# Householder products of the last two row blocks in float32 instead of three bf16 parts

## The chip, the core and the metric

The kernel runs on one core of a Trainium2 chip. The metric is device time in microseconds (us) of one launch of the whole program. TensorE (PE in the profile) multiplies matrices, with a row of its own for the loads of its stationary operand (PEld); VectorE (DVE), ScalarE (ACT) and GpSimd (POOL) do the element-wise work and small reductions. The engines run their own instruction streams and meet only at semaphores.

## The reference

Four graph layers follow each other, each with a residual and a layer norm. The change lies inside the third, which needs the eigenvectors of a normalised 512x512 Laplacian:

```python
def _L2_gnn_ref(features, A, W1, b1, W2, b2):
    deg = jnp.sum(A, axis=0) + jnp.sum(A, axis=1) - jnp.diagonal(A)
    d_inv_sqrt = jnp.where(deg > 0, jax.lax.rsqrt(deg), 0.0)
    L = jnp.diag(deg) - A
    L_norm = d_inv_sqrt[:, None] * L * d_inv_sqrt[None, :]
    _, U = jnp.linalg.eigh(L_norm)
    agg = jnp.einsum('mn,bnd->bmd', U.T, features)
    h = jax.nn.relu(agg @ W1 + b1)
    out = h @ W2 + b2
    return jnp.einsum('nm,bmd->bnd', U, out)
```

The kernel gets them in the classical way: it first reduces the symmetric matrix to a tridiagonal one with Householder reflections, then finds eigenvalues and vectors of that. Only the reduction (the function `tridiagonal`) is touched.

## The kernel before, in words

The matrix A (512x512, float32) lies in four blocks of 128 rows (`C` = 4). The reduction takes 510 reflections ("steps", one per row of A) in 16 panels of 32 (`NB`); step j of a panel works on `row = base + j`. As rows are finished, the blocks left shrink: `c0` is the first block still needed and `n = C - c0` the number left, 4 in panels 0 to 3, 3 in panels 4 to 7, 2 in panels 8 to 11, 1 in panels 12 to 15.

Within a panel A itself is not changed. Each step does, for its new column x:

1. `norm` (L554 where n is 1 or 2): TensorE sums the squares of x, ScalarE takes the root (L659), and VectorE makes from it a chain of small scalars and the reflection vector v (L381 to L397).
2. `products`: TensorE multiplies A by x. Where n is above 1, A and x are split in three bf16 parts each, whose sum is the float32 value. For each pair of blocks (r, c), three matmuls (one for each part of A, L573) have the three parts of x as their three moving columns; with n = 2 that is 2 x 2 x 3 = 12 matmuls of 3 columns. Where n is 1, a single float32 matmul of A by x does it (L605).
3. `coefs` (L562): TensorE sums over partitions the products of x with the earlier v and w of the panel (`x_on_pairs_sum`, made by VectorE in L466 and L471 and, for the newest pairs, by ScalarE in L675). VectorE turns the coefficients into a correction (`prod_x`, `corr_ae`, L375 to L411). This stands in TensorE's program between the first and the second half of the products.
4. When the products are there, VectorE multiplies them by v (L414), sums them up to y (L416, L425) and the terms of the dot product of v and y (L418 `pp_sum`); TensorE sums that over partitions (L611 `totals`), and VectorE makes the next column x with it (L449). Then step j+1 begins with the norm of x.
5. The bf16 parts of the new x: ScalarE rounds it (L671 `x_parts`), GpSimd makes the two rests (L541 to L543) and signals `parts_ready`, for which the products wait.

At a panel's end A gets the change of 32 reflections: two transposes (L621), a matmul per block (L625), and VectorE adds (L494). Then A is split anew for the next panel (`casts` on ScalarE, L642 and L645; `split` on VectorE, L353 and L356), and the first products wait for that. Where n is 1 there is no split.

The order of all work is written by hand; `dve_did` counts VectorE's instructions and `pos` holds the count at a named one.

Of the kernel before, what the change touches and what calls it, by code (L numbers as in the profile page):

```python
# [7 lines left out]
ALU = mybir.AluOpType  # L8
ACT = mybir.ActivationFunctionType
AX = mybir.AxisListType  # L10
ds = bass.ds

P = 128
# [198 lines left out]
def tridiagonal(nc, k):  # L212
# [11 lines left out]
    with ExitStack() as ctx:  # L224
# [79 lines left out]
        def _(dve):  # L304
# [40 lines left out]
            def split(p, c0):  # L345

                if c0 == C - 1:
                    return
                o = c0 * P
                n_casts = sum(2 * (C - pc0) for pp, _, _, pc0 in panels if pp < p and pc0 < C - 1)  # L350
                for i, r in enumerate(range(c0, C)):
# [9 lines left out]
            def step(j, row, c0, last):  # L361
# [47 lines left out]
                if n > 1:  # L409
                    after("ae", row)  # L410
                    mark(dve.tensor_tensor(v_y_ae[:, :, c0:C, PARTS], corr_ae[:, :, c0:C],  # L411
                                           v[:, c0:C].unsqueeze(1).broadcast_to([P, 2, n]), ALU.mult), "v_corr_ae")
                    dve.wait_ge(product_ready, row + 1)
                    mark(dve.tensor_tensor(v_y_ae[:, 0, c0:C, 0:PARTS], product[:, c0:C, :],  # L414
                                           v[:, c0:C].unsqueeze(2).broadcast_to([P, n, PARTS]), ALU.mult), "v_y")
                    mark(dve.tensor_reduce(y[:, c0:C], product[:, c0:C, :], AX.X, ALU.add), "y_base")  # L416
                    after("v_y")
                    mark(dve.tensor_reduce(pp_sum[:], v_y_ae[:, :, c0:C, :].rearrange("p t c i -> p t (c i)"), AX.X, ALU.add),  # L418
                         "pp", row)
                else:  # L420
                    dve.wait_ge(product_ready, row + 1)
                    mark(dve.tensor_tensor(corr, product[:, c0, 0:1], corr, ALU.add), "pp", row)
                if n > 1:
                    after("y_base")
                    mark(dve.tensor_tensor(y[:, c0:C], y[:, c0:C], corr, ALU.add), "whole", row)  # L425
                    whole = y[:, c0:C]
# [48 lines left out]
            for p, base, steps, c0 in panels:  # L475
# [8 lines left out]
                dve.tensor_copy(vw_t[0:4 * steps, o:N], change[0:4 * steps, 0, o:N]).then_inc(sides_ready, 1)  # L484
                if c0 < C - 1:
                    dve.wait_ge(parts_ready, base + steps)
# [25 lines left out]
        def _(pool):  # L512
# [9 lines left out]
            for p, base, steps, c0 in panels:  # L522
# [3 lines left out]
                for j in range(steps):  # L526
# [11 lines left out]
                    pool.tensor_tensor(side[:, c0:C], side[:, c0:C], whole, ALU.add).then_inc(side_ready, 1)  # L538
                    if n > 1:
                        pool.wait_ge(x0_ready, row + 1)  # L540
# [6 lines left out]
        def _(pe):  # L547
# [31 lines left out]
            for p, base, steps, c0 in panels:  # L579
                n = C - c0  # L580
                for j in range(steps):
# [12 lines left out]
                    if j == 0:  # L594
                        pe.wait_ge(dve_did, pos["split", p] if n > 1 else pos["changed", p, C - 1])
                    if n > 1:
                        if row:
# [6 lines left out]
                    else:  # L604
                        pe.matmul(product[:, c0, 0:1], A[:, c0, c0 * P:N], vwv[:, c0, x_slot, 1:2],  # L605
                                  start=True, stop=True).then_inc(product_ready, 1)
                        if j:
                            coefs(row, j)
# [25 lines left out]
        def _(act):  # L634
            def casts(p, c0, where):
                if c0 == C - 1:
                    return
# [11 lines left out]
            for p, base, steps, c0 in panels:  # L649
                n = C - c0  # L650
                casts(p, c0, None)
                for j in range(steps):
                    row = base + j
                    if j == 0:
                        if n == 1:
                            act.wait_ge(dve_did, pos["changed", p, C - 1])
# [9 lines left out]
                    if j + 1 < steps:  # L666
                        act.wait_ge(dve_did, pos["ae_old" if j else "ae", row])
                        act.copy(prod_e[:, c0:C, 0], A[:, c0:C, row + 2]).then_inc(column_ready, 1)
                    if n > 1:
                        act.wait_ge(dve_did, pos["x", row + 1])  # L670
# [1552 lines left out]
```

## Time and profile before

| | |
|---|---|
| median of 3 runs | 4685.79 us (4685.65 to 4686.28) |
| time of the profiled execution | 4684.37 us |
| its span, first to last instruction | 4682.6 us |
| VectorE busy | 3723.7 us, 80% |
| TensorE matmuls busy, weight loads busy | 3243.1 us (69%), 2287.7 us (49%) |
| ScalarE, GpSimd busy | 1335.7 us (29%), 951.9 us (20%) |
| mean granted clock of TensorE | 0.696 of full |

In rows of the profile "PE" is a matmul and "PEld" its weight load, "x4" counts instructions merged in one row, and 128x2 is partitions by elements. A float32 matmul of the program appears as two records (x2), a bf16 one as one. In brackets stands how long the engine was idle before the row and who released it. Ends of matmuls are modelled by the profiler.

### The profile page before, as it was taken

The numbers are of one execution on the slowest core, as the hardware profiler recorded it, in microseconds if no ns is written. First come the engines' busy times: TensorE is split into PE (matmuls) and PEld (weight loads), VectorE is DVE, ScalarE is ACT, GpSimd is POOL, SyncE is SP. The second block draws the span as 40 slices with busy tenths as digits, with TensorE's granted clock in tenths as the row PEclk, the third lists the DMA queues.
The fourth block names the chain that finished last, engine by engine and source line by source line (L and its number), as shares of the span: only waits on it lengthen the run. The fifth ranks groups of instructions, "written<-read, shape, count | busy, mean of one in ns | idle before, by whom it ended". The sixth has DMA issues, their size and how long they took to land. (4 is left out here: it accounts for less than half of the span.)

```text
span 4682.6 us, 77138 instructions
## 1 busy us (share of the span) xinstructions
PE 3243.1 (69%) x21375; PEld 2287.7 (49%) x21375; DVE 3723.7 (80%) x20826; ACT 1335.7 (29%) x4374; POOL 951.9 (20%) x3459
## 2 busy tenths in 40 slices
PE   4677676666666666666658667677956999757764
PEld 4666665555555555566643233332223666523522
DVE  6888898888877777777789999999997995343476
ACT  2333323333333333333324255444431111011000
POOL 2232232223233333222210024322310000000000
PEclk9955555555555555555559889898977999889856
DMA  2000000000000000000000000000000000000001
GB/s 74 2 2 2 2 2 2 1 2 2 2 1 1 1 1 1 1 1 1 1 1 1 1 1 1 1 1 1 1 1 1 1 1 1 0 0 0 0 0 36
DMA packets 14192, 17.63 MB, mean 4 GB/s; under 512 B 408, under 2 KB 10047, under 8 KB 13759
## 3 DMA queue, kind: packets, MB, share of 16 engines
q1 hardware_dynamic: 13758, 12.67, 1.0%
q8 instruction: 173, 2.83, 0.3%
q14 instruction: 261, 2.13, 0.2%
HBM read 8.47 MB, written 4.19 MB: 3 GB/s over the span
## 5 line engine op out<-in xcount | busy, mean ns | idle before, releaser
L611 PE MATMUL totals<-pp_sum,ones 128*128 128x2 f32 x768 | 225.4, 363 | 473.0 <-DVE pp_sum L418 473.0
L1128 DVE SCALAR_TENSOR_TENSOR lanes<-lanes,rows,poly 128x60 f32<-128x60 f32 x2048 | 482.0, 281 | 8.2 <-DVE poly L1147 0.5
L1136 DVE SCALAR_TENSOR_TENSOR poly<-poly,off,lanes 128x60 f32<-128x60 f32 x2048 | 477.2, 270 | 0.0
L573 PEld LDWEIGHTS product<-x_parts,A_parts 128*128 128x128 bf16 x11136 | 435.4, 111 | 56.9 <-DVE A_parts L356 42.6
L573 PE MATMUL product<-x_parts,A_parts 128*128 128x3 bf16 x11136 | 420.8, 168 | 42.9 <-DVE A_parts L356 41.6
L611 PEld LDWEIGHTS totals<-pp_sum,ones 128*128 128x128 f32 x768 | 192.3, 311 | 505.7 <-DVE pp_sum L418 505.7
L532 POOL TENSOR_SCALAR x_scaled<-vwv,sc 128x4 f32<-128x4 f32 (+3 forms) x510 | 175.7, 344 | 1063.2 <-DVE prod_x L375 508.8
L899 PE MATMUL gate_ps<-h_sb,u 128*128 128x512 f32 (+1 forms) x504 | 324.3, 755 | 18.3 <-ACT gate L1016 18.3
L662 ACT ACTIVATE vwv<-v,sc 128x8 f32<-128x8 f32 (+3 forms) x510 | 152.3, 299 | 582.3 <-DVE sc L397 557.1
L562 PE MATMUL coef<-x_on_pairs_sum,ones 128*128 128x4 f32 (+30 forms) x988 | 305.9, 403 | 1.1 <-DVE x_on_pairs_sum L471 0.2
L566 PE MATMUL row_e<-vwv,first 128*128 128x2 f32 (+28 forms) x924 | 282.5, 396 | 0.0
L1034 ACT ACTIVATE signs<-poly 128x1080 bf16<-128x1080 f32 x128 | 141.1, 1102 | 437.4 <-ACTq L65 437.4
L562 PEld LDWEIGHTS coef<-x_on_pairs_sum,ones 128*128 128x128 f32 x988 | 253.4, 317 | 3.5 <-issue 0.7
L566 PEld LDWEIGHTS row_e<-vwv,first 128*128 128x128 f32 x924 | 251.9, 332 | 0.0
L671 ACT CAST x_parts<-vwv 128x4 bf16<-128x4 f32 (+2 forms) x384 | 77.4, 201 | 570.7 <-DVE vwv L449 570.7
L551 PE MATMUL totals<-xx_sum,ones 128*128 128x2 f32 x512 | 148.0, 359 | 121.7 <-DVE xx_sum L458 88.7
L675 ACT ACTIVATE x_on_pairs_sum<-vwv,first 128x4 f32<-128x4 f32 (+1 forms) x494 | 147.0, 298 | 281.6 <-DVE vwv L461 281.6
L935 PE MATMUL both_signs<-signs,identb 128*128 128x480 bf16 x256 | 102.9, 402 | 167.1 <-PEq L65 167.0
L554 PE MATMUL change<-vwv 128*128 128x2 f32 x764 | 201.9, 357 | 8.6 <-DVE sc L452 8.2
L551 PEld LDWEIGHTS totals<-xx_sum,ones 128*128 128x128 f32 x512 | 128.1, 309 | 157.0 <-DVE xx_sum L458 119.3
L554 PEld LDWEIGHTS change<-vwv 128*128 128x128 f32 x764 | 182.8, 319 | 28.6 <-issue 9.7
L449 DVE SCALAR_TENSOR_TENSOR vwv<-x_scaled,totals,y_scaled 128x4 f32<-128x4 f32 (+3 forms) x510 | 116.1, 228 | 96.4 <-PE totals L611 45.6
(498 smaller groups left out, 8210.4 us busy)
## 6 DMA issues: line engine op xcount, KB each, us to landing
out_dram<-x_sb SPq DMA_DIRECT2D x4, 1024.0 KB, 7.3
adj_sb<-adj_dram SPq DMA_DIRECT2D x1, 1024.0 KB, 5.3
alpha<-L_gnn_alpha_train_dram SPq DMA_DIRECT2D x1, 256.0 KB
w<-L_gnn_Wg_dram SPq DMA_DIRECT2D x2, 64.0 KB
w<-L_gnn_W_dram SPq DMA_DIRECT2D x2, 64.0 KB
edge_row<-L_gnn_src_dram SPq DMA_DIRECT2D x1, 128.0 KB
edge_row<-L_gnn_dst_dram SPq DMA_DIRECT2D x1, 128.0 KB
x_sb<-x_dram SPq DMA_DIRECT2D x4, 0.5 KB, 10.7
```

The lines of the kernel that those rows point to most:

```text
L532: link(pool.tensor_scalar(x_scaled[:, c0:C], x, tau, inv_nb, ALU.mult, ALU.mult))
L551: pe.matmul(norm_of(n), k.ones[:], xx_sum[:], start=True, stop=True).then_inc(norm_ready, 1)
L554: last = pe.matmul(norm_of(n), vwv[:, c, j % 2, 1:2].broadcast_to([P, P]), vwv[:, c, j % 2, 1:3], start=(c == c0), stop=(c == C - 1))
L562: pe.matmul(coef[:, 0:used], k.ones[:], on_pairs_sum[:, 0:used], start=True, stop=True).then_inc(coef_ready, 1)
L566: pe.matmul(row_e[:, 0:2 * count].rearrange("p (j t) -> p j t", t=2), first[:, c, row:row + 1].broadcast_to([P, P]), vwv[:, c, 2:2 + count ...
L573: last = pe.matmul(product[:, r, 0:PARTS], parts[:, i, c, r * P:(r + 1) * P], x_parts[:, c, :], start=(c == c0 and i == 0), stop=(c == C - ...
L611: pe.matmul(totals[:, 0:2], k.ones[:], pp_sum[:], start=True, stop=True).then_inc(dot_ready, 1)
L662: act.activation(vwv[:, c0:C, 2 + j, 0:3:2], v[:, c0:C].unsqueeze(2).broadcast_to([P, n, 2]), ACT.Copy, scale=tau).then_inc(vt_ready, 1)
L675: act.activation(on_pairs_sum[:, 2 * j + 2:2 * j + 2 + 2 * new].rearrange("p (j t) -> p j t", t=2), vwv[:, c, 3 + j - new:3 + j, 1:3], ACT ...
L899: last = pe.matmul(here.rearrange("p (b w) -> p b w", w=u.nw), wih_t[:, w + g, :], windows(u), start=True, stop=(u.t == 0))
L1128: pair(dve.scalar_tensor_tensor(out=term[:, way, :], in0=flat, scalar=rows[:, way, row:row + 1], in1=poly[:, b, way, s + 1, :], op0=ALU.su ...
L1136: pair(dve.scalar_tensor_tensor(out=poly[:, b, way, s + 2, :], in0=poly[:, b, way, s, :], scalar=off2[:, way, row:row + 1], in1=term[:, wa ...
```

## The change

In the stage with two blocks left (panels 8 to 11, 128 steps) A and x are no longer split. There are no casts and no `split` at the panel's start, no rounding on ScalarE and no three GpSimd operations in a step. The product becomes four float32 matmuls of one moving column (two row blocks times two column blocks, accumulated), and on TensorE `coefs` now stands ahead of all of them. On VectorE the product has one column, so that y comes of one addition instead of a reduction and an addition, and `pp` sums 4 terms instead of 8 for each of its two outputs.

```diff
--- before.py
+++ after.py
@@ -344,10 +344,10 @@
 
             def split(p, c0):
 
-                if c0 == C - 1:
+                if c0 >= C - 2:
                     return
                 o = c0 * P
-                n_casts = sum(2 * (C - pc0) for pp, _, _, pc0 in panels if pp < p and pc0 < C - 1)
+                n_casts = sum(2 * (C - pc0) for pp, _, _, pc0 in panels if pp < p and pc0 < C - 2)
                 for i, r in enumerate(range(c0, C)):
                     dve.wait_ge(cast_ready, n_casts + i + 1)
                     mark(dve.tensor_tensor(rest[:, r, o:N], A[:, r, o:N], parts[:, 0, r, o:N], ALU.subtract), "rest", p, r)
@@ -411,18 +411,24 @@
                     mark(dve.tensor_tensor(v_y_ae[:, :, c0:C, PARTS], corr_ae[:, :, c0:C],
                                            v[:, c0:C].unsqueeze(1).broadcast_to([P, 2, n]), ALU.mult), "v_corr_ae")
                     dve.wait_ge(product_ready, row + 1)
-                    mark(dve.tensor_tensor(v_y_ae[:, 0, c0:C, 0:PARTS], product[:, c0:C, :],
-                                           v[:, c0:C].unsqueeze(2).broadcast_to([P, n, PARTS]), ALU.mult), "v_y")
-                    mark(dve.tensor_reduce(y[:, c0:C], product[:, c0:C, :], AX.X, ALU.add), "y_base")
+                    if n > 2:
+                        mark(dve.tensor_tensor(v_y_ae[:, 0, c0:C, 0:PARTS], product[:, c0:C, :],
+                                               v[:, c0:C].unsqueeze(2).broadcast_to([P, n, PARTS]), ALU.mult), "v_y")
+                        mark(dve.tensor_reduce(y[:, c0:C], product[:, c0:C, :], AX.X, ALU.add), "y_base")
+                        terms = v_y_ae[:, :, c0:C, :]
+                    else:
+                        mark(dve.tensor_tensor(v_y_ae[:, 0, c0:C, 0], product[:, c0:C, 0], v[:, c0:C], ALU.mult), "v_y")
+                        mark(dve.tensor_tensor(y[:, c0:C], product[:, c0:C, 0], corr, ALU.add), "whole", row)
+                        terms = v_y_ae[:, :, c0:C, 0:PARTS + 1:PARTS]
                     after("v_y")
-                    mark(dve.tensor_reduce(pp_sum[:], v_y_ae[:, :, c0:C, :].rearrange("p t c i -> p t (c i)"), AX.X, ALU.add),
-                         "pp", row)
+                    mark(dve.tensor_reduce(pp_sum[:], terms, AX.XY, ALU.add), "pp", row)
                 else:
                     dve.wait_ge(product_ready, row + 1)
                     mark(dve.tensor_tensor(corr, product[:, c0, 0:1], corr, ALU.add), "pp", row)
                 if n > 1:
-                    after("y_base")
-                    mark(dve.tensor_tensor(y[:, c0:C], y[:, c0:C], corr, ALU.add), "whole", row)
+                    if n > 2:
+                        after("y_base")
+                        mark(dve.tensor_tensor(y[:, c0:C], y[:, c0:C], corr, ALU.add), "whole", row)
                     whole = y[:, c0:C]
                 else:
                     whole = corr
@@ -482,7 +488,7 @@
                 dve.wait_ge(turned_ready, p + 1)
                 dve.wait_ge(half_ready, base + steps)
                 dve.tensor_copy(vw_t[0:4 * steps, o:N], change[0:4 * steps, 0, o:N]).then_inc(sides_ready, 1)
-                if c0 < C - 1:
+                if c0 < C - 2:
                     dve.wait_ge(parts_ready, base + steps)
                 after_all()
                 dve.sem_clear(dve_did)
@@ -536,7 +542,7 @@
                     link(pool.tensor_tensor(side[:, c0:C], corr_ae[:, 1, c0:C], nb.broadcast_to([P, n]), ALU.mult))
                     pool.wait_ge(dve_did, pos["whole", row])
                     pool.tensor_tensor(side[:, c0:C], side[:, c0:C], whole, ALU.add).then_inc(side_ready, 1)
-                    if n > 1:
+                    if n > 2:
                         pool.wait_ge(x0_ready, row + 1)
                         link.start(pool.tensor_tensor(x_parts[:, c0:C, 1], x_next, x_parts[:, c0:C, 0], ALU.subtract))
                         link(pool.tensor_tensor(x_rest[:, c0:C], x_next, x_parts[:, c0:C, 0], ALU.subtract))
@@ -592,8 +598,8 @@
                         pe.wait_ge(dve_did, pos["x" if n <= 2 else "xx", row])
                     norm(j, c0)
                     if j == 0:
-                        pe.wait_ge(dve_did, pos["split", p] if n > 1 else pos["changed", p, C - 1])
-                    if n > 1:
+                        pe.wait_ge(dve_did, pos["split", p] if n > 2 else pos["changed", p, C - 1])
+                    if n > 2:
                         if row:
                             pe.wait_ge(parts_ready, row)
                         middle = c0 + n // 2
@@ -602,9 +608,14 @@
                             coefs(row, j)
                         products(c0, range(middle, C)).then_inc(product_ready, 1)
                     else:
-                        pe.matmul(product[:, c0, 0:1], A[:, c0, c0 * P:N], vwv[:, c0, x_slot, 1:2],
-                                  start=True, stop=True).then_inc(product_ready, 1)
-                        if j:
+                        if j and n == 2:
+                            coefs(row, j)
+                        for r in range(c0, C):
+                            for c in range(c0, C):
+                                last = pe.matmul(product[:, r, 0:1], A[:, c, r * P:(r + 1) * P], vwv[:, c, x_slot, 1:2],
+                                                 start=(c == c0), stop=(c == C - 1))
+                        last.then_inc(product_ready, 1)
+                        if j and n == 1:
                             coefs(row, j)
                     if n > 1:
                         pe.wait_ge(dve_did, pos["pp", row])
@@ -633,7 +644,7 @@
         @block.scalar
         def _(act):
             def casts(p, c0, where):
-                if c0 == C - 1:
+                if c0 >= C - 2:
                     return
                 o = c0 * P
                 for r in range(c0, C):
@@ -652,7 +663,7 @@
                 for j in range(steps):
                     row = base + j
                     if j == 0:
-                        if n == 1:
+                        if n <= 2:
                             act.wait_ge(dve_did, pos["changed", p, C - 1])
                         act.copy(prod_e[:, c0:C, 0], A[:, c0:C, row + 1]).then_inc(column_ready, 1)
                     act.wait_ge(norm_ready, row + 1)
@@ -666,7 +677,7 @@
                     if j + 1 < steps:
                         act.wait_ge(dve_did, pos["ae_old" if j else "ae", row])
                         act.copy(prod_e[:, c0:C, 0], A[:, c0:C, row + 2]).then_inc(column_ready, 1)
-                    if n > 1:
+                    if n > 2:
                         act.wait_ge(dve_did, pos["x", row + 1])
                         act.copy(x_parts[:, c0:C, 0], vwv[:, c0:C, 1 - j % 2, 1]).then_inc(x0_ready, 1)
                     if j + 1 < steps:
```

TensorE, first steps of panel 8 (the first with two blocks left), before: rows from the first product on. The names are the product of A and x, the dot product (`totals`), the norm (`change<-vwv`), the coefficients, and the row that serves the step after (`row_e`).

```order
L573 MATMUL product<-x_parts,A_parts 128x3 x12
L611 MATMUL totals<-pp_sum,ones 128x2
L554 MATMUL change<-vwv 128x2 x2
L573 MATMUL product<-x_parts,A_parts 128x3 x6
L562 MATMUL coef<-x_on_pairs_sum,ones 128x4
L573 MATMUL product<-x_parts,A_parts 128x3 x6
L611 MATMUL totals<-pp_sum,ones 128x2
L566 MATMUL row_e<-vwv,first 128x2
```

The same place in the changed kernel:

```order
L615 MATMUL product<-vwv,A 128x1 x4
L622 MATMUL totals<-pp_sum,ones 128x2
L560 MATMUL change<-vwv 128x2 x2
L568 MATMUL coef<-x_on_pairs_sum,ones 128x4
L615 MATMUL product<-vwv,A 128x1 x4
L622 MATMUL totals<-pp_sum,ones 128x2
L572 MATMUL row_e<-vwv,first 128x2
```

The coefficients moved ahead of all products of their step, and 12 products of 3 columns became 4 of 1 column, each of them float32.

VectorE, in the second step of panel 8, before:

```order
L411 TENSOR_TENSOR v_y_ae<-corr_ae,v 128x2x2
L414 TENSOR_TENSOR v_y_ae<-product,v 128x2x3
L416 TENSOR_REDUCE y<-product 128x2
L418 TENSOR_REDUCE pp_sum<-v_y_ae 128x2
L425 TENSOR_TENSOR y<-y,corr_ae 128x2
L435 SCALAR_TENSOR_TENSOR y_scaled<-y,sc,below 128x2
```

and in the changed kernel:

```order
L411 TENSOR_TENSOR v_y_ae<-corr_ae,v 128x2x2
L420 TENSOR_TENSOR v_y_ae<-product,v 128x2
L421 TENSOR_TENSOR y<-product,corr_ae 128x2
L424 TENSOR_REDUCE pp_sum<-v_y_ae 128x2
L441 SCALAR_TENSOR_TENSOR y_scaled<-y,sc,below 128x2
```

`y` is one addition that now stands ahead of `pp_sum`, and the sum and the addition around `pp_sum` are gone.

VectorE, from the end of panel 7 into panel 8, before:

```order
L484 COPY vw_t<-change 128x384
L488 ISA
L494 TENSOR_TENSOR A<-A,change 128x384 x3
L353 TENSOR_TENSOR rest<-A,A_parts 128x256 x2
L356 TENSOR_TENSOR A_parts<-rest,A_parts 128x256 x2
L381 RECIPROCAL sc<-root 128x1
```

and in the changed kernel:

```order
L490 COPY vw_t<-change 128x384
L494 ISA
L500 TENSOR_TENSOR A<-A,change 128x384 x3
L381 RECIPROCAL sc<-root 128x1
L382 TENSOR_SCALAR sc<-change 128x1
```

Between the last addition to A and the first scalar of the new panel the four operations of the split are gone.

## Rows read from the trace of the kernel before

**Rows 1.** Busy time by stretch (us from the start), granted clock and DMA

```profile
core 0: us, PE busy (x) PEld busy (x) DVE busy (x) ACT busy (x) POOL busy (x), PEclk, DMA share, GB/s
230.00:240.00 10.00, 7.90 (x139) 7.43 (x140) 7.84 (x61) 3.24 (x16) 2.95 (x15) 0.50 0.01 3
1490.10:1640.58 150.48, 94.30 (x704) 87.68 (x704) 116.76 (x831) 47.63 (x231) 46.56 (x225) 0.50 0.01 1
3900.00:4000.00 100.00, 99.33 (x463) 63.26 (x462) 42.27 (x149) 13.80 (x23) 0.38 (x1) 1.00 0.00 1
```

**Rows 2.** Timeline of a step in panel 9, n = 2 (j = 4)

```profile
1503.42 0.23 DVE L449 SCALAR_TENSOR_TENSOR vwv<-x_scaled,totals,y_scaled 128x2 f32<-128x2 f32 x1 [0.26 <-PE totals L611]
...
1503.70 1.01 PE L554 MATMUL change<-vwv 128*128 128x2 f32 x4
...
1504.38 0.17 DVE L471 TENSOR_REDUCE x_on_pairs_sum<-x_on_pairs 128x8 f32<-128x16 f32 x1
...
1505.05 0.16 DVE L381 RECIPROCAL sc<-root 128x1 f32<-128x1 f32 x1 [0.50 <-ACT root L659]
...
1505.26 0.30 PE L573 MATMUL product<-x_parts,A_parts 128*128 128x3 bf16 x6
...
1506.72 0.16 DVE L414 TENSOR_TENSOR v_y_ae<-product,v 128x6 f32<-128x6 f32 x1
...
1506.91 0.17 DVE L418 TENSOR_REDUCE pp_sum<-v_y_ae 128x2 f32<-128x16 f32 x1
...
1507.13 0.59 PE L611 MATMUL totals<-pp_sum,ones 128*128 128x2 f32 x2 [1.57 <-DVE pp_sum L418]
...
1507.86 0.23 DVE L449 SCALAR_TENSOR_TENSOR vwv<-x_scaled,totals,y_scaled 128x2 f32<-128x2 f32 x1 [0.26 <-PE totals L611]
```

**Rows 3.** Timeline, a late step (j = 30) of panel 8

```profile
1471.92 1.01 PE L554 MATMUL change<-vwv 128*128 128x2 f32 x4
...
1472.71 0.28 DVE L471 TENSOR_REDUCE x_on_pairs_sum<-x_on_pairs 128x60 f32<-128x120 f32 x1
...
1475.15 0.16 DVE L414 TENSOR_TENSOR v_y_ae<-product,v 128x6 f32<-128x6 f32 x1
```

**Rows 4.** Timeline of a step with one block left (panel 12), TensorE

```profile
2015.35 0.59 PE L554 MATMUL change<-vwv 128*128 128x2 f32 x2
...
2015.79 0.56 PE L605 MATMUL product<-vwv,A 128*128 128x1 f32 x2
...
2016.22 0.64 PE L562 MATMUL coef<-x_on_pairs_sum,ones 128*128 128x48 f32 x2
```

**Rows 5.** Timeline, the first step of all, where VectorE waits for the product

```profile
51.26 1.44 PE L573 MATMUL product<-x_parts,A_parts 128*128 128x3 bf16 x48 [5.07 <-DVE A_parts L356]
...
52.74 0.17 DVE L414 TENSOR_TENSOR v_y_ae<-product,v 128x12 f32<-128x12 f32 x1 [0.24 <-PE product L573]
```

**Rows 6.** Timeline from panel 8 into panel 9

```profile
1485.32 0.85 PE L554 MATMUL change<-vwv 128*128 128x2 f32 x4
1485.56 0.42 DVE L494 TENSOR_TENSOR A<-A,change 128x256 f32<-128x256 f32 x1 [0.43 <-PE change L625]
...
1486.80 0.98 DVE L356 TENSOR_TENSOR A_parts<-rest,A_parts 128x256 bf16<-128x256 f32 x2
...
1487.69 0.16 DVE L381 RECIPROCAL sc<-root 128x1 f32<-128x1 f32 x1
...
1488.96 0.16 DVE L414 TENSOR_TENSOR v_y_ae<-product,v 128x6 f32<-128x6 f32 x1
```

**Rows 7.** Groups by shape on VectorE: busy us, mean ns, idle before

```profile
L418 DVE TENSOR_REDUCE pp_sum<-v_y_ae 128x2 f32<-128x32 f32 x128 | 23.7, 185 | 0.0
...
L418 DVE TENSOR_REDUCE pp_sum<-v_y_ae 128x2 f32<-128x16 f32 x128 | 21.7, 170 | 0.0
...
L414 DVE TENSOR_TENSOR v_y_ae<-product,v 128x6 f32<-128x6 f32 x128 | 20.0, 156 | 0.0
```

**Rows 8.** Timeline in a later, dense stage of 128-column float32 matmuls

```profile
3989.66 0.53 PEld L1404 LDWEIGHTS horner_ps<-M,moved_x 128*128 128x128 f32 x4
```

## The prediction

> **What bounds the kernel now.** I first read the busy time by stretch. In the stage with two blocks left VectorE is busy 117 of 150 us, TensorE 94 and its weight loads 88, at a granted clock of 0.50 [rows 1]. No engine is full, so this is a chain of dependent small operations, and only the chain's length counts. The timeline of one step shows it [rows 2]. VectorE makes x at 1503.42; TensorE forms its norm from 1503.70 to 1504.71; the root comes back and VectorE starts on it at 1505.05; its scalars and corrections run until L414 at 1506.72; `pp_sum` starts at 1506.91; TensorE sums it over partitions from 1507.13; the next x starts at 1507.86. The step takes 4.44 us. The products are not in this chain. Their last bf16 matmuls start at 1505.26 and end at 1505.56, 1.16 us ahead of L414, and over all 128 steps with two blocks VectorE was idle for 0.0 us ahead of L414 [rows 2, 7]. So the split of x, with its three GpSimd operations, is hidden today in that slack, and so is its removal. What has to be read is whether the new products still fit into it.
>
> **The change, part by part.**
>
> *One float32 matmul in a stream.* With one block left, norm, float32 product and coefficients follow each other on TensorE. They start at 2015.35, 2015.79 and 2016.22, which is 0.44 and 0.43 us apart [rows 4]. The two-block norm, two float32 matmuls, takes 1.01 us and a single one 0.59 [rows 2], 0.42 more for the second. I take 0.43 us for each float32 matmul that follows another without a gap, and 0.57 for one that starts on an idle TensorE (between 0.56 and 0.59 [rows 2, 4]). The four new matmuls cost 4 x 0.43 = 1.72 us, with one moving column as with two or more. The twelve bf16 matmuls that they replace took 0.3 us for six.
>
> *When the new product is there.* The norm ends at 1504.71. Behind it now stand the coefficients. They need `x_on_pairs_sum`, finished at 1504.38 + 0.17 = 1504.55. TensorE starts 0.05 us behind VectorE (`pp_sum` ends at 1507.08, its matmul starts at 1507.13). So they end at 1504.55 + 0.05 + 0.57 = 1505.17; in a stream behind the norm they would end at 1504.71 + 0.43 = 1505.14, nearly the same. The products end at 1505.17 + 1.72 = 1506.89. VectorE follows TensorE by 0.04 us where L414 waited for the product (51.26 + 1.44 = 52.70, start at 52.74) [rows 5]. L414 then starts at 1506.93 instead of 1506.72, **0.21 us late** [rows 2].
>
> *The same late in a panel.* The corrections have grown, which gives the products more time, but so has `x_on_pairs_sum`, for which everything behind it on TensorE now waits. It ends at 1472.71 + 0.28 = 1472.99; coefficients 1473.61; products 1475.33; L414 at 1475.37 instead of 1475.15, **0.22 us late** [rows 3]. The two growths cancel, so I take 0.21 for each of the 31 steps behind the first in four panels: 124 x 0.21 = **+26.0 us**. Behind L414 all of it goes through: `pp_sum`, the matmul over partitions and the next x are one chain without slack [rows 2].
>
> *VectorE's instructions.* One operation fewer, behind `pp_sum`, lies in the 0.26 us that VectorE idles ahead of x [rows 2], so it is worth nothing; if that idle were gone it would give its 0.07 us. `pp_sum` adds 4 terms instead of 8 for each output; from 32 input elements to 16 it fell from 185 to 170 ns [rows 7], so 8 fewer elements give some 8 ns, and L414 some 2 more: 128 x 0.01 = **-1.3 us**.
>
> *The start of the four panels.* Today the last addition to A ends at 1485.56 + 0.42 = 1485.98, the split until 1486.80 + 0.98 = 1487.78 holds VectorE, the first scalar of the panel starts at 1487.69 and L414 1.27 us behind it at 1488.96 [rows 6]. Without the split the root decides: the norm ends at 1485.32 + 0.85 = 1486.17, and the scalar follows a norm by 0.34 us (1504.71 to 1505.05 [rows 2]): 1486.51, which puts L414 at 1487.78. The products start behind the norm and end at 1486.17 + 1.72 = 1487.89, L414 at 1487.93. There too the product is last, but 1.03 us are won. Four such places, **-4.1 us**.
>
> *Costed at nothing.* ScalarE's rounding and GpSimd's three operations: the slack above covers them. The change takes away `parts_ready` and adds no wait to the steps except that the products are queued behind the coefficients, counted above. No DMA is touched.
>
> The sum: 26.0 - 1.3 - 4.1 = +20.6 us. On the profiled execution, 4684.37 us, that makes 4705.0; the median of the runs shown is 1.4 us above it, so I predict **4706 us**, +0.44%.
>
> **A rule weighed against the rows.** TensorE was granted 0.50 in ten microseconds in which small matmuls kept it busy 7.90 of 10 us, and 1.00 where 128 columns and more kept it busy 99.33 of 100 [rows 1]. The new stage will be above the first of these: per step, norm to products 3.2 us, dot product and row vector 1.0, in 4.65. The Trainium skill, page "TensorE: Matmul & The Clock Gate", section "Part 1: The HAM clock gate", has the default as throttled to 1.2 GHz, and sustained TensorE activity as what releases 2.4 GHz. By that rule a step that packs TensorE densely would come out faster, the rival below; by the rows of small matmuls it stays at 0.50.
>
> **The rivals.**
>
> *The product is later still.* The next x started 0.14 us behind the matmul that released it (1507.72 to 1507.86 [rows 2]), not 0.04. If L414 waits like that, 0.10 us more in each of 124 steps: +12.4, **4718 us**. For it speaks that this release occurs in every step; against it, L414 itself waited 0.04 in rows 5, and x takes its scalar from the sum, which L414 does not. Chance 0.15.
>
> *The product still fits (not slower).* On TensorE, at the four matmuls: if each took under 1.72 - 0.21 = 1.51 us over four, 0.38 us instead of 0.43, nothing would be late and only -1.3 and -4.1 would be left: **4680 us**, within 0.2%. For it: the two new matmuls of a row block are accumulated and differ in nothing but weights; nothing in the trace has four in a row at a panel's steps. Against it: the spacing of 0.42 to 0.44 is the same for three sorts of weights [rows 2, 4]. Chance 0.10.
>
> *The clock rises (faster).* At a clock of 1.00 four loads of float32 weights were done in 0.53 us [rows 8], where the norm's four records take 1.01 [rows 2]. Then the norm shrinks by 0.4 to 0.5 us, say 0.4, the dot product, two records, by half of that, no product is late, and 124 steps give -74: with the two small terms **4606 us**. It decides once the grant is at 1.00 in most of a step; a grant for a part gives a part. Against it: 7.90 of 10 us busy and 0.50 all through [rows 1]. Chance 0.07.
>
> The forecast itself has 0.66, with a range of its own of 4697 to 4714 (0.07 us to either side in each step); 0.02 are left for what I do not see.
>
> **The numbers.** A measurement of this kernel tells about 0.2% from no change, 9.4 us. Slower by more than that: the forecast and the first rival, 0.81. Within: the second rival and a rest, 0.11. Faster: the clock, 0.08. The range reaches from 4692, below the forecast's own, to 4724, above the first rival.
>
> **What the changed profile would show.** VectorE idle ahead of the first use of the product (L414 before), with the product as releaser, about 0.2 us x 128 = 27 us; step length 4.64 instead of 4.43 us; product matmuls 0.43 us apart; x to x over the panel starts shorter by about 1.0 us; granted clock 0.50 in the stage; GpSimd's x_parts operations gone there. Wrong is the prediction if the product's matmuls come closer than 0.43 us, or if the clock is not 0.50.

## The result, and the profile after

The changed kernel takes **4715.65 us** (median of 3 runs, 4714.60 to 4719.16) against 4685.79 before: ratio 1.0065, 95% interval 1.0042 to 1.0088. It is slower by 29.9 us, inside the predicted range and on the predicted side; the forecast was +20.6. Its profiled execution is the slowest of the three, 4719.16 us with a span of 4717.3.

A step in panel 9 of the changed kernel, j = 4, in the timeline (the same step as in [rows 2]; from L414 on the line numbers moved by 6 to 11):

```profile
1510.38 0.23 DVE L455 SCALAR_TENSOR_TENSOR vwv<-x_scaled,totals,y_scaled 128x2 f32<-128x2 f32 x1 [0.36 <-PE totals L622]
...
1510.66 1.02 PE L560 MATMUL change<-vwv 128*128 128x2 f32 x4
...
1511.30 0.17 DVE L477 TENSOR_REDUCE x_on_pairs_sum<-x_on_pairs 128x8 f32<-128x16 f32 x1
...
1511.62 0.57 PE L568 MATMUL coef<-x_on_pairs_sum,ones 128*128 128x12 f32 x2
...
1512.01 0.16 DVE L381 RECIPROCAL sc<-root 128x1 f32<-128x1 f32 x1 [0.53 <-ACT root L670]
1512.04 1.84 PE L615 MATMUL product<-vwv,A 128*128 128x1 f32 x8
...
1513.59 0.17 DVE L411 TENSOR_TENSOR v_y_ae<-corr_ae,v 128x4 f32<-128x4 f32 x1
...
1513.92 0.16 DVE L420 TENSOR_TENSOR v_y_ae<-product,v 128x2 f32<-128x2 f32 x1 [0.17 <-PE product L615]
...
1514.12 0.16 DVE L424 TENSOR_REDUCE pp_sum<-v_y_ae 128x2 f32<-128x8 f32 x1
...
1515.06 0.23 DVE L455 SCALAR_TENSOR_TENSOR vwv<-x_scaled,totals,y_scaled 128x2 f32<-128x2 f32 x1 [0.37 <-PE totals L622]
```

The root comes back 1.35 us behind the norm's start (1510.66 to 1512.01), as before. The reader is to see the line of L420: VectorE was ready for the product behind L411, and now sits idle for 0.17 us until TensorE releases it. The idle time is less than the delay, because two VectorE operations overlap when nothing holds the second: before, L414 started 0.08 us behind the start of L411, at j = 30 too (1475.07 to 1475.15), and here L420 starts 0.33 us behind it. The eight rows of the four product matmuls (two each) run from 1512.04 to 1513.88. The use of the product starts 3.26 us behind the norm's start; in [rows 2] it was 3.02. The step takes 4.68 us instead of 4.44. From the use of the product to the next x nothing has changed: 1.14 us in both. The operation that is gone there shows only as more idle time ahead of x, 0.37 us instead of 0.26.

A late step, j = 30 of panel 8, to be held against [rows 3]:

```profile
1478.77 1.01 PE L560 MATMUL change<-vwv 128*128 128x2 f32 x4
...
1479.52 0.28 DVE L477 TENSOR_REDUCE x_on_pairs_sum<-x_on_pairs 128x60 f32<-128x120 f32 x1
...
1479.95 0.66 PE L568 MATMUL coef<-x_on_pairs_sum,ones 128*128 128x64 f32 x2 [0.16 <-DVE x_on_pairs_sum L477]
...
1480.40 1.81 PE L615 MATMUL product<-vwv,A 128*128 128x1 f32 x8
```

Here the coefficients wait for VectorE's sum, which the bracket of L568 names. The products end at 1482.21, 3.44 us behind the norm's start. In the kernel before the coefficients already followed that sum by the same 0.15 us (it ended at 1472.99 [rows 3]), but nothing waited for them:

```profile
1473.14 0.66 PE L562 MATMUL coef<-x_on_pairs_sum,ones 128*128 128x64 f32 x2
```

From panel 8 into panel 9 (against [rows 6]), also the timeline:

```profile
1492.61 0.85 PE L560 MATMUL change<-vwv 128*128 128x2 f32 x4
1492.85 0.42 DVE L500 TENSOR_TENSOR A<-A,change 128x256 f32<-128x256 f32 x1 [0.43 <-PE change L636]
...
1493.32 1.87 PE L615 MATMUL product<-vwv,A 128*128 128x1 f32 x8
...
1493.79 0.16 DVE L381 RECIPROCAL sc<-root 128x1 f32<-128x1 f32 x1 [0.52 <-ACT root L670]
...
1495.23 0.16 DVE L420 TENSOR_TENSOR v_y_ae<-product,v 128x2 f32<-128x2 f32 x1
```

The split is gone, VectorE starts on the root 0.52 us behind its last addition to A instead of 1.71, and L420 starts 2.62 us behind the norm's start where L414 started 3.64 behind it. From x to x this place takes 8.06 us instead of 9.08.

Busy time of panel 9's steps in the changed kernel (columns as in [rows 1]: us, then PE, PEld, DVE, ACT, POOL busy, granted clock, DMA):

```profile
1495.00:1640.00 145.00, 128.49 (x541) 122.03 (x541) 107.73 (x756) 37.42 (x183) 27.49 (x124) 0.50 0.00 1
```

TensorE is busy 128.49 of 145 us, 89%, where it was 63%, and the granted clock is still 0.50. Over the whole stage (1340 to 1965 us) it is 88%, at the same clock.

Groups by shape on VectorE (as [rows 7]):

```profile
L420 DVE TENSOR_TENSOR v_y_ae<-product,v 128x2 f32<-128x2 f32 x128 | 20.7, 162 | 20.5 <-PE product L615 17.5
...
L424 DVE TENSOR_REDUCE pp_sum<-v_y_ae 128x2 f32<-128x8 f32 x128 | 20.6, 161 | 0.0
```

The first use of the product waited 17.5 us for TensorE in sum, of 20.5 us idle; the forecast of that sign was 27 us, which left the overlap of VectorE's operations out. `pp_sum` became 9 ns shorter, but the multiplication ahead of it 6 ns longer (162 against 156).

Where the time went, from three profiles of each kernel (the first ones and the repetitions below). "Stage" is from the first x of panel 8 to the first x of panel 12, read off the starts of L449 or L455. The first x of a panel is made in its first step, so the stage holds 127 of the 128 two-block steps (three of them panel starts) and the first step of panel 12.

| us | before | changed |
|---|---|---|
| stage with two blocks | 599.7, 599.4, 599.3 | 626.1, 625.3, 625.5 |
| start of the span to last x of the reduction | 2397.6, 2397.1, 2396.0 | 2424.8, 2421.5, 2421.5 |
| last x to the end of the span | 2285.1, 2283.4, 2286.4 | 2292.5, 2292.4, 2288.1 |

The reduction accounts for 25.7 us on average (2422.6 against 2396.9); some 6 us show up behind it (2291.0 against 2285.0), in stages that the change does not touch.

### The profile page after: what moved, and what is told of

Read it like the earlier page. It is cut to its first block and busy times, and to the rows that moved or that the text cites. A ratio compares the mean times of both kernels' runs of the same rounds, so it can differ in the third digit from the quotient of the medians.

```text
span 4717.3 us, 75434 instructions
## 1 busy us (share of the span) xinstructions
PE 3423.7 (73%) x20863; PEld 2467.0 (52%) x20863; DVE 3713.1 (79%) x20682; ACT 1304.6 (28%) x4230; POOL 879.0 (19%) x3075
## 5 line engine op out<-in xcount | busy, mean ns | idle before, releaser
L579 PEld LDWEIGHTS product<-x_parts,A_parts 128*128 128x128 bf16 x9600 | 348.4, 110 | 47.9 <-DVE A_parts L356 35.5
L579 PE MATMUL product<-x_parts,A_parts 128*128 128x3 bf16 x9600 | 338.6, 167 | 36.0 <-DVE A_parts L356 34.8
L568 PE MATMUL coef<-x_on_pairs_sum,ones 128*128 128x4 f32 (+30 forms) x988 | 305.4, 402 | 8.4 <-DVE x_on_pairs_sum L477 1.8
L615 PE MATMUL product<-vwv,A 128*128 128x1 f32 x1276 | 306.7, 351 | 0.8 <-DVE A L500 0.8
L615 PEld LDWEIGHTS product<-vwv,A 128*128 128x128 f32 x1276 | 302.3, 333 | 1.2 <-DVE A L500 1.1
L568 PEld LDWEIGHTS coef<-x_on_pairs_sum,ones 128*128 128x128 f32 x988 | 253.1, 316 | 16.4 <-issue 7.9
L455 DVE SCALAR_TENSOR_TENSOR vwv<-x_scaled,totals,y_scaled 128x4 f32<-128x4 f32 (+3 forms) x510 | 116.1, 228 | 108.5 <-PE totals L622 60.9
```

The source lines that it names most:

```text
L568: pe.matmul(coef[:, 0:used], k.ones[:], on_pairs_sum[:, 0:used], start=True, stop=True).then_inc(coef_ready, 1)
L579: last = pe.matmul(product[:, r, 0:PARTS], parts[:, i, c, r * P:(r + 1) * P], x_parts[:, c, :], start=(c == c0 and i == 0), stop=(c == C - ...
L615: last = pe.matmul(product[:, r, 0:1], A[:, c, r * P:(r + 1) * P], vwv[:, c, x_slot, 1:2], start=(c == c0), stop=(c == C - 1))
```

## The experiments

**Coefficients between the products.** The matmul of the coefficients stands behind the first row block's two products, as in the kernel before, instead of ahead of all four.

```diff
-                        if j and n == 2:
-                            coefs(row, j)
                         for r in range(c0, C):
+                            if j and n == 2 and r == C - 1:
+                                coefs(row, j)
                             for c in range(c0, C):
```

> The changed kernel with the coefficients, in the stage with two blocks left, behind the first two product matmuls instead of ahead of all four; nothing else. Stage time is from the first x of panel 8 to the first x of panel 12: 599.7 us before, 626.1 in the changed kernel. Theory A: in the changed kernel the coefficients wait for x_on_pairs_sum and start 0.96 us behind the norm's first matmul where a dense stream would give 0.86, and the whole product stands behind them; with a product half as the next thing behind the norm the stream is dense, the product ends 0.10 us earlier in 124 steps, and the stage takes 614 us. Rival B: the lateness is the pace of the four float32 matmuls alone and the place of the coefficients does not matter: 626 us. A step could also lose where prod_x now waits for later coefficients: then more than 626.

Measured: 4693.09 us (10 runs) against 4686.06 for the kernel before in that job, ratio 1.0015 (1.0005 to 1.0024), so slower than the kernel before by about 0.15%. The stage takes 606.2 us, 19.9 less than in the changed kernel and more than the 12 expected (626 to 614). Its step j = 4 of panel 9:

```profile
1503.48 1.02 PE L560 MATMUL change<-vwv 128*128 128x2 f32 x4
...
1504.13 0.17 DVE L477 TENSOR_REDUCE x_on_pairs_sum<-x_on_pairs 128x8 f32<-128x16 f32 x1
...
1504.36 0.99 PE L615 MATMUL product<-vwv,A 128*128 128x1 f32 x4
...
1505.21 0.58 PE L568 MATMUL coef<-x_on_pairs_sum,ones 128*128 128x12 f32 x2
...
1505.64 0.99 PE L615 MATMUL product<-vwv,A 128*128 128x1 f32 x4
...
1506.67 0.16 DVE L420 TENSOR_TENSOR v_y_ae<-product,v 128x2 f32<-128x2 f32 x1
```

The products start 0.88 us behind the norm, and from there every matmul follows the one before in 0.43 us; the product is used 3.19 us behind the norm's start, at all j up to 24. Theory A holds, with a larger effect late in the panel than I had worked out: in the changed kernel the coefficients start 0.15 us behind the end of VectorE's sum (1511.47 to 1511.62, and 1479.80 to 1479.95), and since that sum moves from 0.81 us behind the norm's start at j = 4 to 1.03 at j = 30, everything behind it moves along. Here it does not.

**One product matmul less.** The second row block's first column block is left out, and with it a part of the product.

```diff
                         for r in range(c0, C):
-                            for c in range(c0, C):
+                            first_c = C - 1 if n == 2 and r == C - 1 else c0
+                            for c in range(first_c, C):
...
-                                                 start=(c == c0), stop=(c == C - 1))
+                                                 start=(c == first_c), stop=(c == C - 1))
```

> The changed kernel with one of the four product matmuls of each two-block step left out (the second row block's first column block; part of the product is missing). Theory A: what makes the steps longer is that the product's end is 0.26 us late; without one matmul (0.43 us) it is in time, L420 waits for nothing, and steps fall back to 4.43 us early in a panel: stage 595 to 597 us. Rival C: the steps are longer for another reason (the new VectorE form, more work on TensorE in the norm's way): stage stays at 610 to 626 us.

Measured: stage 595.2 us, steps mostly of 4.41 to 4.46 us early in a panel, 4.55 in the middle (before: 4.57) and 4.64 late. 4682.63 us in 8 runs, ratio 0.9992 (0.9982 to 1.0003). VectorE's first use of the product waits for TensorE in none of the two-block steps. So the end of the product makes the steps longer, and neither the new VectorE form nor the place of the coefficients costs anything without it: with three matmuls the whole loss is gone, and the stage is 4.5 us shorter than before, most of it at the panels' starts (x to x 7.89 us).

**One product matmul more.**

```diff
+                        if n == 2:
+                            pe.matmul(product[:, c0, 0:1], A[:, c0, c0 * P:(c0 + 1) * P], vwv[:, c0, x_slot, 1:2],
+                                      start=True, stop=True)
                         for r in range(c0, C):
                             for c in range(c0, C):
```

> The changed kernel with a fifth float32 matmul ahead of the product's four in each two-block step (its result is overwritten). Theory A: all is in one stream ahead of the path, so each step grows by one matmul, 0.42 to 0.43 us, in 128 steps: stage 680 us. Rival: TensorE has slack left or the clock rises with a denser stream: clearly less than 680 us and a granted clock above 0.50 in the stage.

Measured: stage 679.5 us, 53.4 more than in the changed kernel, which is 0.42 us for each of the 127 two-block steps in it; 4767.56 us in 2 runs, ratio 1.0171 (1.0151 to 1.0191). Busy time by stretch, columns as above:

```profile
1500.00:1640.00 140.00, 124.64 (x529) 118.46 (x528) 92.05 (x654) 32.75 (x161) 23.74 (x108) 0.50 0.00 1
```

TensorE is busy 124.64 of 140 us and the clock stays at 0.50. A float32 matmul of one column costs its 0.42 us on the path. As a test of the clock this is weak: the steps grew with the matmul, and the busy share is 89.0% where it was 88.6% in the changed kernel.

**The x_parts operations kept.** ScalarE's rounding and GpSimd's three operations run in the two-block steps, and nobody reads their results. The lines below are two of three places; the third keeps VectorE's wait for `parts_ready` at the panel's end.

```diff
...
-                    if n > 2:
+                    if n > 1:
                         pool.wait_ge(x0_ready, row + 1)
...
-                    if n > 2:
+                    if n > 1:
                         act.wait_ge(dve_did, pos["x", row + 1])
```

> The changed kernel with ScalarE's rounding of x and GpSimd's three x_parts operations kept in the two-block steps, where nobody reads them. Of the changed profile x_on_pairs (L472) is 0.030 us shorter than before at equal size (176 against 206 ns at 16 elements). Theory D: GpSimd's x_parts operations run beside it and hold it up; kept, it is back at 206 ns, x_on_pairs_sum is 0.03 us later, and the coefficients and the product with it where they wait for it: stage 626 to 630 us. Rival: the difference has another source and stays at 176 ns: 626 us.

Measured: stage 630.1 us, 4.0 more than in the changed kernel (and 4.6 to 4.8 more than in its two repetitions below); 4718.82 us in 2 runs, which at 4713.31 and 4724.32 lie too far apart to show 4 us. The group of `x_on_pairs` at 16 elements, by shape, here and then in the changed kernel:

```profile
L472 DVE TENSOR_TENSOR x_on_pairs<-vwv 128x16 f32<-128x16 f32 x4 | 0.8, 206 | 0.1
```

```profile
L472 DVE TENSOR_TENSOR x_on_pairs<-vwv 128x16 f32<-128x16 f32 x4 | 0.7, 176 | 0.1
```

It is 206 ns with the GpSimd operations beside it and 176 ns without, and 0.03 us in each of 124 steps are 3.7 us, near the 4.0 measured, because the coefficients wait for this sum. ScalarE's rounding was kept as well; that GpSimd's operations are what holds VectorE up was not separated from it. So the removal that I costed at nothing was worth some 4 us, but only since the change had put this sum on the path.

**Coefficients earlier late in the panel.** As the first experiment, but from j = 24 on the coefficients stand behind the first product instead of the second. The lines below are against the first experiment's kernel.

```diff
-                            if j and n == 2 and r == C - 1:
-                                coefs(row, j)
                             for c in range(c0, C):
+                                if j and n == 2 and (r, c) == ((C - 1, c0) if j < 24 else (c0, C - 1)):
+                                    coefs(row, j)
```

> The kernel of e1 with the coefficients behind the first product matmul instead of the second where j is 24 or more. In e1 steps early and in the middle wait for the product (use 3.19 us behind the norm's start), but from j = 28 on for the coefficients (their end at 2.39, prod_x at 2.43 instead of 2.40, use at 3.30). Theory: with coefficients 0.43 us earlier and the same stream these steps fall back to the 4.64 of before: 0.07 us less in 5 to 8 steps of four panels, stage 604 to 605 us instead of 606.2. Rival: coefficients then wait for x_on_pairs_sum and break the stream as in the changed kernel: no gain or a loss.

Measured: stage 604.5 us, late steps 4.63 instead of 4.71; 4691.85 us in 10 runs, ratio 1.0013 (1.0004 to 1.0023). It is the best order of the float32 form that I tried, and still 6.6 us slower than the kernel before.

**The split moved off VectorE, steps in bf16.** Of the change only the panel's first step is kept; the split goes to GpSimd and ScalarE. The lines below are GpSimd's part; ScalarE's casts, the semaphores and the first two steps on TensorE and VectorE are not shown.

```diff
...
+                if n == 2:
+                    for i, r in enumerate(range(c0, C)):
+                        pool.wait_ge(cast2_ready, 4 * k2p + i + 1)
+                        pool.tensor_tensor(rest[:, r, o:N], A[:, r, o:N], parts[:, 0, r, o:N], ALU.subtract)\
+                            .then_inc(rest2_ready, 1)
...
+                    if n == 2 and j == 0:
+                        for i, r in enumerate(range(c0, C)):
+                            pool.wait_ge(cast2_ready, 4 * k2p + 2 + i + 1)
+                            pool.tensor_tensor(parts[:, 2, r, o:N], rest[:, r, o:N], parts[:, 1, r, o:N], ALU.subtract)\
+                                .then_inc(split2_ready, 1)
...
```

> The kernel before, with one thing of the change kept: in the two-block panels the first step alone has the float32 product and waits for no split. The split for the other 31 steps, which stay bf16, is taken from VectorE: its four subtractions go to GpSimd, and ScalarE's four casts stand in gaps of the first step. Stage from the first x of panel 8 to the first x of panel 12: 599.7 us before. Theory A: the panel starts win what they win in the changed kernel (x to x 8.06 instead of 9.08 us, and 10.98 instead of 12.00 into panel 8), and the other steps stay at 4.42 to 4.65 us: stage 596.7, in all -4 us, 4682 us. Rival: GpSimd's subtractions of 128x256 and ScalarE's casts get in the way of the first two steps' chain (root, x_scaled, x_parts; VectorE's operations on two SBUF inputs beside GpSimd, which the changed profile showed 0.030 us longer each): the gain is eaten, stage 599 to 602 us. The Trainium skill, page SBUF - State Buffer, section SBUF: two separate sides, has one of the two engines fully blocked while the other holds their common port; by that a subtraction on GpSimd could hold VectorE for its whole length.

Measured: 4683.28 us (11 runs) against 4685.24 (21 runs) for the kernel before, ratio 0.9995 (0.9986 to 1.0004), which is no difference; stage 597.8 us, 1.9 less than before and between the 596.7 of theory A and the 599 of its rival. From x to x the panel start takes 8.38 us and the step behind it 4.77, together 13.15 where the kernel before takes 9.08 + 4.47 = 13.55 and the changed kernel's start alone would give 8.06 + 4.47 = 12.53. So 0.6 of the 1.0 us won are lost again. The timeline shows where:

```profile
1485.07 0.67 POOL L539 TENSOR_TENSOR rest<-A,A_parts 128x256 f32<-128x256 f32 x1 [0.55 <-ACT A_parts L686]
1485.10 0.66 DVE L393 TENSOR_TENSOR off_panel<-sc 128x1 f32<-128x1 f32 x1
...
1487.39 1.29 POOL L557 TENSOR_TENSOR A_parts<-rest,A_parts 128x256 bf16<-128x256 f32 x2
1487.55 0.53 DVE L458 SCALAR_TENSOR_TENSOR vwv<-x_scaled,totals,y_scaled 128x2 f32<-128x2 f32 x1 [0.36 <-PE totals L642]
```

L393 multiplies one column by one column on VectorE and takes 0.16 us elsewhere; beside GpSimd's subtraction it takes 0.66, and both end together. L458, the next x, takes 0.53 instead of 0.23. The Trainium skill, page "SBUF - State Buffer", section "SBUF: two separate sides", has the two engines share one pair of ports as an exclusive lock, when VectorE reads two inputs there; by that rule the one waits for the whole operation of the other, and L393 does, to 0.02 us. The small operations of the step do not show this. In the run with the x_parts operations kept:

```profile
1513.69 0.19 POOL L548 TENSOR_TENSOR x_rest<-vwv,x_parts 128x2 f32<-128x2 f32 x1
1513.70 0.20 DVE L472 TENSOR_TENSOR x_on_pairs<-vwv 128x16 f32<-128x16 f32 x1
```

Here VectorE is held up by 0.03 us, not by GpSimd's 0.19; the profile's times on GpSimd are rough, and no run settles the difference.

**Both kernels again.** The kernel before twice more, the changed kernel twice more, unchanged.

> The changed kernel itself, once more. Its reduction to tridiagonal form grew by 25.3 us in its profile, but its median by 29.9. Theory: the remaining 4.6 us are variation of the later stages from one execution to the next (the stage behind the eigenvectors took 6.9 us more at a granted clock of 0.60 instead of 0.81, with the same instructions): in this job's runs the difference of medians is between 22 and 29 us, and that stage comes at either clock. Rival: the change costs something behind the reduction in every execution: 30 us again.

> The kernel before, profiled once more. What follows the reduction takes 2285.1 us in its first profile and 2292.5 and 2292.4 in both of the changed kernel; 6.9 us of that lie in one stage of 135 small float32 matmuls, which takes 34.7 us at a granted clock of 0.79 and 41.6 us at 0.58. Theory E: that stage is taken at one or the other clock by chance of the execution, in the kernel before as well: over 37 us here or in the next run. Theory F: where the reduction ends decides it, and the kernel before is always at the high clock: 34 to 36 us in both.

> The kernel before a third time, as the run ahead of it: theory E over 37 us in that stage in this or the other run, theory F 34 to 36 us in both.

> The changed kernel a third time. Reduction to the last x of the tridiagonal form 24 to 27 us behind the kernel before of the same job. Theory E: the later stage may come at the higher clock too, below 40 us; theory F: 41 to 42 us at 0.58 again.

Measured: the changed kernel takes 4716.76 us (4 runs, 4715.75 to 4717.90) against 4685.24 (21 runs, 4682.40 to 4688.35), ratio 1.0068 (1.0052 to 1.0083). My expectation of 22 to 29 us was missed: it is 31.5, as its rival had it. The single executions of the last job are 4711.49 for the changed kernel and 4682.17, 4684.14 and 4679.94 for the kernel before. A later stage of small float32 matmuls, behind the eigenvectors (135 rows, two to a matmul), in the first profiles of the kernel before and of the changed one (busy time by stretch, columns as above):

```profile
4029.50:4064.20 34.70, 22.78 (x135) 20.45 (x135) 10.36 (x15) 0.00 (x0) 0.00 (x0) 0.79 0.00 1
```

```profile
4057.30:4098.90 41.60, 29.67 (x135) 27.14 (x135) 10.36 (x15) 0.00 (x0) 0.00 (x0) 0.58 0.00 0
```

The same 135 rows and 15 VectorE operations take 34.7 us at a granted clock of 0.79 and 41.6 at 0.58. In the three profiles of the kernel before the stage takes 34.7, 35.2 and 40.5 us, in those of the changed one 41.6, 41.6 and 38.1. Theory F falls: neither kernel is bound to one clock there. But theory E does not explain all either, since the changed kernel was late behind the reduction in each of three profiles (by 1.7 to 9.1 us against those of before). Other kernels of this study end the part behind the reduction in 2286.4 (three products) to 2292.4 us (coefficients earlier late).

The traces narrow this down. Between two VectorE instructions that every profile has (in the first profile of before the one on `adj_sb` at 3844.49 and the one that makes `at_src` at 4351.17 us; the stage above lies between), the twelve profiles take one of three times: 506.7 us once at a mean granted clock of 0.87, 510.0 to 510.7 in seven at 0.86, and 516.4 or 516.5 in four at 0.85. The kernel before has 506.7, 510.7 and 510.3, the changed one 516.5, 516.5 and 510.1; that is 5.1 of the 6 us. The size of the delay does not decide it: the coefficients earlier late (stage 604.5 us) have 516.4, the fifth product (679.5 us) 510.0. So some 4 to 6 of the 30 us come from later stages, most of it from this stretch and its clock; why the changed kernel met the longest one twice in three profiles, and none of the three profiles of before did, stays open.

## Why the prediction was right

*The chain and the slack.* Right. The product was not on the path before and is now; without one of its matmuls the whole loss vanishes (595.2 us), with one more the stage grows by 0.42 us a step.

*The price of a float32 matmul.* Right: 0.43 us forecast from the spacing with one block left, 0.427 measured within the stream of four. The rival that four in a row come closer falls.

*When the product is there.* The mechanism was right and the term mis-sized: forecast 0.21 us a step, measured 0.24 (0.238 from the stage: 626.1 - 599.7 + 3 x 1.02 for the three starts inside it, over 124 steps). The step that was off is "TensorE starts 0.05 us behind VectorE". For the coefficients it is 0.12 us to the weight load and 0.15 to the matmul row. The trace of before had this: the late step's sum ended at 1472.99 [rows 3], and its coefficients' row starts at 1473.14. I had taken the release from `pp_sum`. What differs is in the packed trace, which holds the semaphore instructions that the timeline leaves out: the weight load of `totals` carries the wait for VectorE itself, and starts 0.05 us behind it in all 128 steps. The coefficients have two waits, for ScalarE and for VectorE. The load carries the one for ScalarE, whose operation ended some 0.3 us earlier, and the one for VectorE stands on a semaphore instruction of 0.051 us ahead of it (at j = 30 sum 1479.80, that instruction 1479.84, load 1479.92). The load starts 0.12 us behind the sum in all 124 steps. No run exchanges the two waits. Against the 0.10 us worked the shorter `x_on_pairs` (-0.03) and a stream 0.03 shorter than 0.57 + 1.72, from the coefficients' start to the products' end: 2.26 us (1511.62 to 1513.88).

*The same late in a panel.* Right that the growth of the corrections and of `x_on_pairs_sum` cancel: the step grows by 0.24 at j = 4 and by 0.24 at j = 30 of panel 9 (4.89 against 4.65). What I did not ask is what the order of the coefficients costs: it is 19.9 of the 26.4 us, since with the coefficients between the products only the pace of the matmuls is left.

*VectorE's instructions, -1.3 us.* Not there: `pp_sum` gave 9 ns and the multiplication took 6 back. That the operation behind `pp_sum` is worth nothing was right.

*The panel starts, -4.1 us.* Right: 1.02 us at each of the three inside the stage, and into panel 8 from 11.6 to 12.0 us before to 10.2 to 11.0 in the changed kernel's three profiles.

*Costed at nothing: ScalarE's and GpSimd's operations.* Wrong by some 4 us in the changed kernel's favour, as the kept operations show.

*The rivals.* "The product is later still" took a delay of 0.14 us at L414; it was 0.04 to 0.05. Its size of 4718 us is nearer to the measured 4715.65 than the forecast's 4706, and the measured time lies 1.7 us above the 4714 that the forecast gave itself; but it comes about in another way, by the late coefficients and the later stages. The clock did not rise: at 88% busy the grant is 0.50 through the whole stage. By the Trainium skill's rule of page "TensorE: Matmul & The Clock Gate", section "Part 1: The HAM clock gate", a busy TensorE is released to 2.4 GHz; the trace of this stage does not agree.

The sum against the measurement: 20.6 forecast, 25.7 in the reduction. Of the 5.1 more, 3.4 are the step's 0.24 us in place of 0.21 and 1.3 the VectorE term. The other 4.2 of the 29.9 come from the later stages, which no term of the forecast had; without them, by an estimate from 4685.79 and 25.7, the median would have been 4711.5, inside the forecast's own range.

## What to carry to other kernels

An operation that is hidden in slack is worth its price only while the slack is longer than what replaces it: read the slack (here 1.16 us) and the new stream's end, from the first matmul to the first reader, before counting instructions. When work is queued behind a matmul that waits for another engine, it starts with that wait and not with its own inputs; put what is ready first, and the waiting matmul as late as its reader allows. Time a release from the same place in the program: two releases of TensorE by VectorE, one with a single wait and one with two, differed by 0.07 us at the load and by 0.1 us at the matmul's row.

## What the runs showed of the hardware

The twelve bf16 product matmuls of a panel's first step, in the kernel before (panel 9, granted clock 0.50):

```profile
1487.83 0.48 PE L573 MATMUL product<-x_parts,A_parts 128*128 128x3 bf16 x12 [1.66 <-DVE A_parts L356]
```

- A bf16 matmul of 3 columns with its weight load came every 0.03 us, at a granted clock of 1.00 (48 in 1.44 us [rows 5]) as at 0.50 (12 in 0.48 us, the row above). A float32 matmul of one column with its load came every 0.42 to 0.43 us at 0.50: one of these takes about as long as a dozen of the others, so that four in place of twelve were the longer work.
- A VectorE operation on single columns took 0.66 instead of 0.16 us beside a GpSimd subtraction of 128x256 elements in SBUF, while the two behind it took their usual 0.22 us.
- TensorE at 89% busy kept a granted clock of 0.50, its level of 1.2 GHz, for 145 us, and the whole stage of 626 us was at 0.50. One later stage of float32 matmuls of 128 columns (135 rows) took 34.7 us at 0.79 and 41.6 us at 0.58, and 34.7 to 40.5 us in three profiles of one kernel.
- A weight load that itself carried the wait for VectorE started 0.05 us behind VectorE's end; one behind a separate semaphore instruction of 0.051 us that carried it started 0.12 us behind.
